# Seventy-two unread gathers on GpSimd in the second stage of a graph layer

## The diff under test

GpSimd makes a list of 128 places in the table, 97 rows apart, and issues 72 gathers of rows of `p_table` into a buffer that nothing reads: six of each row count. Before each group of six it waits until all gathers before have landed (`ahead[0]` stands at 128 when the stage begins, and each gather adds 16), and after the last group it waits again. Its old work, the wait for the eight chunks and the memset of `agg`, comes behind.

```diff
+            places = sb("places", [P, 1], I32)
+            unread = sb("unread", [P, 8, F])
+            unread_in = ahead[0]
...
                 gp.tensor_copy(base_c[:, CHUNKS, 0:2], base_s[:, 2 * GROUPS:])
+                gp.iota(places[:], [[0, 1]], base=5, channel_multiplier=97, allow_small_or_imprecise_dtypes=True).then_inc(made, 1)
+                gp.wait_ge(made, 4)
+                for k, count in enumerate((128, 127, 126, 125, 124, 120, 96, 64, 32, 16, 8, 2)):
+                    after(gp, unread_in, 128 + 6 * 16 * k)
+                    for n in range(6):
+                        gp.indirect_dma_start(out=unread[0:count, n, :], out_offset=None, in_=p_table,
+                                              in_offset=bass.IndirectOffsetOnAxis(ap=places[0:count], axis=0)
+                                              ).then_inc(unread_in, 16)
+                gp.wait_ge(unread_in, 128 + 6 * 16 * 12)
                 gp.wait_ge(s_counted, EARLY)
                 gp.wait_ge(s_kept, 16 * EARLY)
                 gp.memset(agg[:], 0.0)
```

## What the kernel has to compute

```python
total_edge = concatenate([node_feats[src], node_feats[dst], edge_feats], axis=-1)
nbr_filter = sigmoid(_bn(total_edge @ W1.T + b1, g1, bt1))
nbr_core = softplus(_bn(nbr_filter, g2, bt2))
h = nbr_filter * nbr_core
agg = segment_sum(h, dst, num_segments=N_NODES)
new_node = _bn(agg, g3, bt3)
# node_feats + new_node, then x + that, then a layernorm over the 64 features
```

## Where the time went without the edit

| | us |
|---|---|
| median of 2 runs | 2459.78 (2457.95 to 2461.62) |
| profiled execution, its own time | 2458.61 |
| its span in the profile | 2456.8 |
| GpSimd busy | 1739.3 (71%) |
| VectorE busy | 1030.7 (42%) |
| TensorE busy (matmul) | 981.9 (40%) |
| ScalarE busy | 551.4 (22%) |
| second stage, from the first to the third stage's first GpSimd operation | 1968.19 to 2097.33 |

### Its profile

One profiled execution on the slowest core, in us unless ns is written; L12 is line 12 of the kernel. 1 busy time (PEld: TensorE's weight loads), 2 busy tenths in 40 slices (PEclk: granted clock), 3 DMA queues, 4 the chain that ended last, 5 costly groups with the idle time before them and its releaser, 6 DMA issues. The chain is left out here.

```text
span 2456.8 us, 20099 instructions
## 1 busy us (share of the span) xinstructions
PE 981.9 (40%) x5708; PEld 438.4 (18%) x5708; DVE 1030.7 (42%) x1546; ACT 551.4 (22%) x530; POOL 1739.3 (71%) x1675
## 2 busy tenths in 40 slices
PE   5443333333333333333333333333333300677776
PEld 4111100001000000101001010000000100577762
DVE  3333322222222222232222232222223299699997
ACT  1000000000000000000000000000000097899965
POOL 7777777777777777777777777777777710688753
PEclk9655555555555555555555555555555555799998
DMA  7666555555555555555555555677755499788942
GB/s 227 162 155 166 123 124 128 128 125 123 124 123 133 130 125 124 124 123 124 124 133 122 124 123 123 156 205 207 201 125 123 107 352 390 268 295 296 297 122 105
DMA packets 247388, 404.66 MB, mean 165 GB/s; under 512 B 66782, under 2 KB 132124, under 8 KB 234736
## 3 DMA queue, kind: packets, MB, share of 16 engines
q1 hardware_dynamic: 141417, 290.49, 39.6%
q0 software_dynamic: 50048, 51.30, 11.6%
q10 hardware_dynamic: 55819, 61.63, 9.2%
HBM read 295.52 MB, written 107.76 MB: 164 GB/s over the span
## 5 line engine op out<-in xcount | busy, mean ns | idle before, releaser
L400 POOL DMA_INDIRECT rows<-p_table,src_idx x1496 | 1411.4, 943 | 456.0 <-issue 456.0
L449 PE MATMUL xg_ps<-ident,rows 128*128 128x128 f32 x564 | 236.8, 461 | 940.5 <-DMA rows<-p_table,src_idx 936.2
L576 ACT ACTIVATE z_sb<-z_ps 128x512 f32<-128x512 f32 x196 | 116.7, 596 | 1756.0 <-PE z_ps L473 1699.0
L726 DVE TENSOR_TENSOR z_sb<-z_sb,xg_ps 128x512 f32<-128x512 f32 x141 | 96.9, 687 | 967.3 <-PE xg_ps L449 944.0
L473 PE MATMUL z_ps<-into_z,with_w 128*64 128x512 f32 (+1 forms) x784 | 379.9, 1071 | 0.1
L449 PEld LDWEIGHTS xg_ps<-ident,rows 128*128 128x128 f32 x564 | 95.0, 189 | 1266.6 <-DMA rows<-p_table,src_idx 1029.2
L1042 POOL TENSOR_TENSOR h_buf<-h_buf,s_all 128x1536 f32<-128x1536 f32 x66 | 223.5, 3424 | 59.5 <-ACT h_buf L1013 59.5
L698 DVE TENSOR_TENSOR into_z<-d_in,node_ps 84x1024 f32<-84x1024 f32 x196 | 235.1, 1200 | 34.7 <-DMA d_in<-dst_f 34.7
L449 PE MATMUL q_ps<-ident,rows 128*128 128x128 f32 x186 | 76.8, 459 | 255.5 <-DMA rows<-p_table,src_idx 252.3
L728 DVE BATCH_NORM_STATS2 stats<-z_sb 128x512 f32 (+1 forms) x196 | 135.7, 692 | 60.0 <-DVEq L723 32.9
L1053 PE MATMUL sum_ps<-near,h_rows 128*64 128x84 f32 x3128 | 128.9, 238 | 66.2 <-DVE agg L1107 62.6
(11 more groups left out here) (150 smaller groups left out, 736.9 us busy)
## 6 DMA issues: line engine op xcount, KB each, us to landing
s_all<-edge_mem SPq DMA_DIRECT2D x102, 768.0 KB, 7.6
d_in<-dst_f SPq DMA_DIRECT2D x97, 672.0 KB
edge_mem<-z_sb ACTq DMA_DIRECT2D x97, 512.0 KB, 4.9
into_z<-e_main SPq DMA_DIRECT2D x98, 336.0 KB
near<-near_mem SPq DMA_DIRECT2D x65, 504.0 KB, 4.7
near_mem<-near_one SPq DMA_DIRECT2D x97, 336.0 KB, 4.0
rows<-p_table,src_idx POOLq DMA_INDIRECT x1496, 3.5
agg<-edge_mem SPq DMA_DIRECT2D x8, 768.0 KB, 7.8
```

The costliest lines, as they stand in the source:

```text
L400: gp.indirect_dma_start(out=to[0:size.tile, t, h, :], out_offset=None, in_=table, in_offset=bass.IndirectOffsetOnAxis(ap=which, axis=0)).t ...
L449: mm = pe.transpose(xg_ps[s][:, t * size.tile:(t + 1) * size.tile], rows[s][0:size.tile, t, :, :].rearrange("p h f -> p (h f)"), ident[0:s ...
L576: act.activation(z_sb[s][:, 0:size.half], z_ps[s % 2][:, 0:size.half], ACT.Copy).then_inc(e_copied, 1)
L726: v.tensor_tensor(z, z, xg_ps[s][:, part], ALU.add).then_inc(z_copied, 1)
```

## A guess before measuring

GpSimd's chain of twelve waited gather groups was to bound the second stage, its memset ending near 2117, about 25 us after VectorE. Added to 2459.8 this gave 2485 us, range 2463 to 2510.

## Measured

Run time went up by 1.9%.

The changed kernel takes 2507.97 us (median of 2 runs, 2507.39 to 2508.54), against 2459.78 before: ratio 1.019 with an interval of 1.0173 to 1.0206, or 48 us more. The profiled execution took 2508.54 us, its span is 2506.7.

A forecast was written before the change was run, and what follows sets the result against it.

The forecast's parts named there:

- The path: Second stage: GpSimd's memset ends near 2117, about 25 us after VectorE's 2091.9, so GpSimd's end decides.
- An even group: Second stage, six gathers beside the loads: starts take 6.2 us, landing 5.2 us, about 11.4 us a group.
- The last groups: End of GpSimd's gather chain: the last two groups, with the queues emptying, take some 9 us each, to 2101.
- The uneven counts: GpSimd's gather chain: row counts that don't divide evenly over 16 engines add an estimated 5 us, to 2106.
- the worst count: Among the gathers' row counts, 127 above all divides badly, perhaps going on a single engine; no separate size in the main sum.
- the tail of the forecast: Slow case: a group of 127 rows crawls on one engine behind the loads, 30 us of its own, giving about 2515.
- The loads: Second stage: VectorE's loads lose some bandwidth, but the twelve slots hold ahead of it; no time added.
- The likeliest time, 2485: Whole kernel: 2459.8 + 25, some 2485 us; within 2% 0.87, slower by over 2% 0.12.

## Review

### Why the prediction was right on the path and short on the size

**The main cause.** GpSimd issued the 72 gathers in twelve groups, each waiting until the one before had landed. This chain took 160.3 us, the 10.55 us memset of `agg` came behind it, and together they ended 172.0 us into the second stage, 32 us after VectorE, whose end had closed the stage before. The stage grew from 129.1 to 176.3 us, and that is 47 of the 48 us of the result. What shows it is the run in which the same 72 gathers were issued but a group waited only for the group before the last: the chain took 105.8 us and the kernel 2475.9, only 14.7 over the kernel before.

**The path.** The prediction said that GpSimd, nearly free before, would end last and that VectorE's delay would not matter. Both held: VectorE waited 36.9 us for GpSimd at the end of the stage.

**An even group.** Predicted: 11.4 us while the loads run, from six starts in 6.2 us and a landing of 5.2. With 128 rows in the four uneven groups, groups of 128 took 12.4 us on average (11.9 to 13.2). The landings measured 5.4 us at the median over that run; but from the start of a sixth gather to the next group 6.2 us went by (0.95 us busy and 5.24 idle), and the forecast had let the landing run from the gather's start. The last groups were to get short once the DMA queues emptied; but behind the group of 16 rows GpSimd still waited 4.6 us, as chunk stores ran on until about then, and only those of 8 and 2 rows fell to some 8 us, with 1.4 us of idle time between them. An evenly divided chain took 140.0 us, where the prediction had 132: a miss of 8 us.

**The uneven counts, the step that failed.** They were to cost 5 us altogether, and cost 20.3: the chain was 160.3 us with them and 140.0 with 128 rows in their place. A gather of 127 rows took GpSimd 2.55 us instead of 0.95, six times, and landed in 12.0 us instead of 5.9. That is 14.1 us more for its group than for that of 128 rows (26.8 against 12.7). Another 5.7 us of the 20.3 are one stop inside the group of 125 rows, which came only in runs with uneven counts and whose cause is open. The direction and the worst count were named, the size was a guess with no row behind it; the tail of the forecast, 30 us more for the group of 127 rows, was about twice what that group cost. With the twelve groups in the opposite order the group of 127 rows took 29.7 us, 9 of them in such a stop, where a group of 128 rows took 8.7, so neighbours in time did not make it long.

GpSimd's time for one gather does not simply grow with the row count. All from the changed kernel's timeline:

| rows | 127 | 124 | 125 | 126 | 120 | 128 | 96 | 64 | 32 | 16 | 8 and 2 |
|---|---|---|---|---|---|---|---|---|---|---|---|
| us | 2.55 | 1.29 | 1.20 | 0.98 | 0.98 | 0.95 | 0.92 | 0.90 | 0.86 | 0.84 | 0.85 |

The Trainium skill, "DMA: Bandwidth & Descriptors", section "Why a DMA increments its semaphore by 16 and not by 1", says that a transfer uses the largest number of engines up to 16 that divides the slowest dimension of both its sides (here taken to be the row count), and one for 127; it excepts some direct copies on trn2, which go over all 16. By that rule 127 rows would go over one engine, 124 over four, 125 over five, 126 over fourteen and 120 over fifteen; the order of the measured durations agrees, with 126 and 120 rows level at 0.98 us. Rows per engine by that rule would be 127, 31, 25, 9, 8, 8, 6, 4, 2 and 1 in the order of the table. All the durations lie within about 0.03 us of 0.84 us plus 13.4 ns for each of these rows, an estimate fitted to the table, so it seems to be the longest share that counts and not the number of engines. The traces here name no engine for a packet, so the spread itself isn't seen in them, only the packets: 864 for six gathers of 127 rows, 288 for six of 124 or 125, 192 for six of 126, 120 or 128.

**The loads.** The forecast gave VectorE's loads a small loss that the twelve slots for chunks would hide. The slots did not hold it: VectorE ended 16.0 us later in the stage, 12.0 us of it waiting for chunks. It was hidden only because GpSimd ended later still. It came from the uneven counts above all: with 128 rows in their place the delay was 3.4 us, with the five groups of 124 to 128 rows alone 13.0, with six gathers of 127 rows alone 5.8, and with the groups in the opposite order, where the gathers of 127 rows came behind the loads, 7.3. While the gathers of 127 rows ran, all DMA moved 294 GB/s, where the kernel before moved 374 and the one with 128 rows in their place 395. With 128 rows in the four groups and each group waiting only for the one before the last, the 72 gathers cost 5.4 us in all.

**The rest.** Of the 49.9 us that the span grew, 2.5 came in the first stage, where the same gathers took 946 ns each instead of 943. Nothing in the forecast had a place for that. The likeliest time, 2485, was 23 us low: 15 from the uneven counts and 8 from the even groups, while the 2.5 us of the first stage and a barrier 1.1 us shorter than before nearly cancel. The measured 2508.0 us lay 2 us inside the range's upper bound of 2510. No term of the forecast put it there, and that it fell inside was luck.

### What to carry to other kernels

An engine that is idle for most of a stage isn't free: work that waits for its own landings grows by a landing for each round trip, and where the stage's closing work stands behind it, that chain can become the stage's end. Room for two groups in place of one and a second semaphore took the chain from 160 us to 106. Choose row counts with care: a gather of 128, 126 or 120 rows took GpSimd 0.95 to 0.98 us, one of 124 or 125 rows 1.2 to 1.3, and one of 127 rows 2.55, and beside those of 127 rows all DMA together moved 294 GB/s instead of 374. So gather one row more than 127 and ignore it.

### What the runs showed of the hardware that was not expected

- A few rows cost GpSimd nearly as much to gather as many: 2 rows took 0.85 us and 128 rows 0.95. The exceptions are 124, 125 and above all 127 rows (1.29, 1.20 and 2.55 us).
- But for 127 rows (12.0 us), a gather's landing depends less on its size than on what else moves: 128 rows landed in 5.9 us at the median beside the chunks and 16 rows in 5.3, 8 rows in 2.1 us once all was quiet. With 128 rows in the four uneven groups the group of 8 rows fell beside the chunk stores and took 11.5 us instead of 8.1.
- GpSimd stopped inside a group for no wait that the program has: 6.0 us ahead of the sixth gather of 125 rows, again 5.9 us at the same place with the first five groups alone, and 9.3 us ahead of the fourth gather of 127 rows in the opposite order. With the groups overlapped, with the gathers of 127 rows alone, and with no counts of 124 to 127 rows, no such stop came. The cause stays open.
- The first stage's 1,496 gathers, untouched by any edit, took 943 ns each in the kernel before and in the one with 128 rows and overlapped groups, 946 in the changed kernel and in four variants of it, and 951 with one group of 127 rows alone, which is 11.6 us of that kernel's 18.7. All four times of that kernel lay between 2475.8 and 2479.3 us, so it looks like a property of the built program and not of one execution. The cause wasn't tried, and it is a reason to compare stages and not only times.
- The barrier behind the memset took 1.1 us in the opposite order, 4.3 in the changed kernel and 6.2 with 128 rows in the four groups; the cause is open, and the length of a stage that ends on GpSimd isn't known closer than that.
